# Products of ones on TensorE through the first node stage of a two-layer graph network

## What was changed

A new tile of ones in bf16 is filled by VectorE as the stage opens. TensorE then does sixteen products of these ones, 512 columns each, into a PSUM bank that nothing reads, and two more at the end of each iteration of its pipeline. The bank comes free because the results of `make_c` move into the second half of the two banks of `turn_x0`. The first of the sixteen waits for the ones alone; the wait for the bias comes behind the sixteen.

```diff
-        p_c = [ps(f"p_c{i}") for i in range(2)]
+        p_c = [p_x0[i][:, 256:512] for i in range(2)]
+        p_spare = ps("p_spare")
+        ones_b = sb("ones_b", [P, 512], BF16)
...
-        split = sem("n_split")
+        split, ones_ready = sem("n_split"), sem("n_ones_ready")
...
+            def keep_warm(times):
+
+                for _ in range(times):
+                    nc.tensor.matmul(p_spare[:, :], ones_b[:, 0:P], ones_b[:, :], start=True, stop=True)
...
+            pe.wait_ge(ones_ready, 1)
+            keep_warm(16)
             pe.wait_ge(made, 1)
-            pipeline(pe, NBLK, DEEP, [(1, product), (0, turn), (6, make_c), (5, turn_x0)])
+            pipeline(pe, NBLK, DEEP, [(1, product), (0, turn), (6, make_c), (5, turn_x0), (0, lambda s: keep_warm(2))])
...
+            V.memset(ones_b[:, :], 1.0).then_inc(ones_ready, 1)
             link(V.tensor_copy(part[:, 0, :, :], rows[0:3, NSB:NSB + 2, :]))
```

## The computation

```python
def _block(x, w, b, g, be):
    return jax.nn.relu(_ln(x @ w + b, g, be))
...
    flow_d2t = direction(row < col, ...)          # segment_sum over the edges of one direction
    flow_t2d = direction(row > col, ...)
    flow_total = jnp.concatenate([flow_t2d, flow_d2t], axis=1)
    upd = _block(flow_total, node_w, node_b, node_g, node_be)
    upd = upd + _block(xn, self_w, self_b, self_g, self_be)
    return jnp.concatenate([upd, x_split], axis=1)
...
x = _layernorm(x + _L0_gnn_ref(x, ...), axis=-1)
x = _layernorm(x + _L1_gnn_ref(x, ...), axis=-1)
```

## Baseline

| what | value |
|---|---|
| time, median of 3 runs | 5292.72 us (5280.61 to 5308.46) |
| the profiled execution's own time | 5294.4 us |
| its span | 5292.7 us |
| mean granted clock of TensorE over the span | 0.892 |
| first turn of the first node stage | at 2934.51 us |
| TensorE idle ahead of it, until the bias was made | 5.45 us |
| last product with the node weights | at 3102.2 us |

### Profiler output for the unedited kernel

How to read it: one execution, slowest core, us unless ns; L and a number is a source line. 1 busy time by engine, 2 the same in 40 slices (tenths; PEclk the granted TensorE clock), 3 DMA queues, 4 the chain that set the end, 5 groups by cost and what they waited for, 6 DMA issues and landing times. The chain is left out here.

```text
span 5292.7 us, 101099 instructions
## 1 busy us (share of the span) xinstructions
PE 4100.6 (77%) x23535; PEld 2723.7 (51%) x23536; DVE 4081.2 (77%) x9357; ACT 3114.1 (59%) x12311; POOL 3894.9 (74%) x3918
## 2 busy tenths in 40 slices
PE   1444444444999999999999877787877779999998
PEld 1333333333888888888888642232323234445444
DVE  6676676665888888888888557777777669999998
ACT  3111111113777777777777566666666558888887
POOL 2677777776887777777777247777777758888887
PEclk9677777776999999999999569999999989999998
DMA  8433343332333333333335123333333450000000
GB/s 300 140 114 113 116 122 114 113 116 84 102 100 95 99 100 93 100 97 95 99 99 70 38 93 104 109 105 109 104 109 105 118 47 5 5 4 4 4 4 4
DMA packets 272658, 470.30 MB, mean 89 GB/s; under 512 B 94695, under 2 KB 177754, under 8 KB 272298
## 3 DMA queue, kind: packets, MB, share of 16 engines
q0 software_dynamic: 115840, 243.64, 17.4%
q1 hardware_dynamic: 144454, 187.72, 12.1%
q10 hardware_dynamic: 12004, 34.83, 1.6%
HBM read 373.68 MB, written 92.28 MB: 88 GB/s over the span
## 5 line engine op out<-in xcount | busy, mean ns | idle before, releaser
L1086 POOL DMA_INDIRECT e_u<-u_table,e_rec x928 | 952.4, 1026 | 352.2 <-issue 271.1
L1757 PE MATMUL m_p_q<-m_q,m_onehot 128*128 128x512 f32 x1856 | 909.9, 639 | 305.8 <-DVE mix_sum L1802 252.0
L1695 POOL DMA_INDIRECT m_q<-x_table,m_rec x928 | 898.3, 968 | 298.6 <-issue 267.7
L727 POOL DMA_INDIRECT records<-b_stage,b_islot x832 | 847.3, 1018 | 317.9 <-issue 249.5
L1757 PEld LDWEIGHTS m_p_q<-m_q,m_onehot 128*128 128x128 f32 x1856 | 357.7, 202 | 857.2 <-issue 710.0
L2062 ACT ACTIVATE f_prod<-f_p_u,f_agg 128x64 f32<-128x64 f32 x3136 | 691.0, 430 | 131.5 <-PE f_p_u L1975 122.9
L1802 DVE TENSOR_TENSOR mix_sum<-mix_sum,m_p_q 128x512 f32 x928 | 636.2, 686 | 132.1 <-DVE mix_sum L1802 42.5
L750 ACT COPY b_stage<-b_features 128x256 f32<-128x256 f32 x208 | 84.3, 405 | 953.1 <-DMA records<-b_stage,b_islot 905.3
L1711 ACT ACTIVATE m_q<-m_q,m_rec 128x160 f32<-128x160 f32 x928 | 320.9, 416 | 396.3 <-DMA m_q<-x_table,m_rec 396.1
L1225 ACT ACTIVATE e_h_t<-e_p_turn,gb 128x512 f32<-128x512 f32 x464 | 335.3, 773 | 356.6 <-PE e_p_turn L1132 355.9
L1149 PE MATMUL e_p_v<-w,e_h_t 128*128 x3712 | 498.5, 290 | 0.0
(11 more groups left out here) (305 smaller groups left out, 9764.9 us busy)
## 6 DMA issues: line engine op xcount, KB each, us to landing
b_line_b<-edge_lines SPq DMA_DIRECT2D x52, 1024.0 KB
records<-b_pad_rec ACTq DMA_DIRECT2D x1, 33408.0 KB, 101.9
e_rec<-records SPq DMA_DIRECT2D x58, 576.0 KB
m_rec<-records SPq DMA_DIRECT2D x58, 576.0 KB
b_features<-in_edge_attr_dram SPq DMA_DIRECT2D x207, 128.0 KB
e_u<-u_table,e_rec POOLq DMA_INDIRECT x928
m_q<-x_table,m_rec POOLq DMA_INDIRECT x928
records<-b_stage,b_islot POOLq DMA_INDIRECT x832, 2.2
```

Source lines behind the costliest of these rows:

```text
L727: nc.gpsimd.indirect_dma_start(dram["rec"], bass.IndirectOffsetOnAxis(ap=islot[0:rows, r, j:j + 1], axis=0), stage[0:rows, r, j, :], None) ...
L1086: nc.gpsimd.indirect_dma_start(u[:, r, j, :], None, dram["u"], bass.IndirectOffsetOnAxis(ap=index[:, q, j, R_COL:R_COL + 1], axis=0)).then ...
L1695: nc.gpsimd.indirect_dma_start(q[:, r, j, 0:QROW], None, dram["x1"], bass.IndirectOffsetOnAxis(ap=index[:, g, j, R_COL:R_COL + 1], axis=0))\
L1757: nc.tensor.matmul(p_q[s.slot(SUMS) * T + j][:, :], onehot[:, s.slot(SUMS), j, :], q[:, r, j, Q_X:QEND], start=True, stop=True).then_inc(s ...
```

## Measured

Change in run time: -0.62%.

The kernel with the change takes 5256.79 us (5250.02 to 5277.43), the kernel before beside it 5289.81 us: 33 us less, a ratio of 0.9938 (95% interval 0.9916 to 0.996). The profiled execution spans 5260.0 us against 5292.7.

The account below looks back on a forecast made before the run. TensorE at the low clock was taken to bound the first node stage. 49 blocks falling from 3.46 to 2.4 us save 52 us, less about 3 for the opening, written as net 48: 5245 us, range 5224 to 5290.

Parts of the forecast that it names:

- TensorE at the low clock set the pace of the stage: First node stage: TensorE busy all 20.00 us at clock 0.50, a block 3.46 us; ScalarE works 2.05, VectorE 2.11.
- the sixteen products at the opening put the stage on the high clock: Opening of the first node stage: the dense run starts it at 2.4 GHz; two products in each block help hold it.
- The price: First node stage: opening run lasts 5 to 7 us but costs about 3; two products add 0.43 us per block.
- A block of 2.4 us: First node stage: each block falls from 3.46 to 2.4 us, so 49 blocks save 49 x 1.06 = 52 us.
- the 0.24 us for handoffs: Each block: allowance for handoffs between three nearly even engines, taking TensorE's 2.16 us to a block of 2.4.
- The way to the other side: First node stage: clock falls back to 0.50, each block pays 0.86 us, 42 in all, 5338 us; slower given 0.10.
- the moved results of the small product cost nothing: PSUM banks: moving a small product into another bank was said to cost nothing visible.

## Looking back

### Why the prediction came out as it did

The main cause of the 33 us: two products of ones in each block of 128 nodes keep TensorE at 2.4 GHz through the first node stage, where it ran at 1.2 before. The granted clock in the middle of the stage went from 0.50 to 1.00, and a block from 3.43 to 2.77 us. With the two products in each block and no opening run the kernel took 5266.84 us where the whole change, on the same chip, took 5267.17 and the kernel before 5295.76. With the sixteen of the opening alone the clock fell back and the time was that of the kernel before.

Point by point:

- *That TensorE at the low clock set the pace of the stage, so that the clock was worth most of the block:* right. Before, TensorE counted as busy for all of 20 us at a clock of 0.50 while VectorE and ScalarE had 12.69 and 11.37.
- *That the sixteen products at the opening put the stage on the high clock and the two per block only help to hold it:* wrong in its weights. The sixteen do raise the clock within their 5.68 us. Left alone, they lost it in the third block, and that kernel took 5295.53 us, a ratio of 1.0007 (0.9992 to 1.0022) to the kernel before. The two alone raise it too, during the second block. Of the two parts they are needed and they are enough; the sixteen are not needed. From the last sum of the edge stage to the last turn of this one, the kernel with the two alone took 142.9 us, the whole change 143.4 and 142.9 in two profiles, the kernel before 172.2. The prediction's two parts did work as it said in the change itself, but it gave the decisive one only a share in holding the clock.
- *The price, about 3 us for the opening and 0.43 us for two products at the high clock:* right for the sixteen and for the products themselves. The first turn came 2.75 us later. A pair of products at the high clock is listed with 0.59 us and a single one with 0.38, so they follow each other by 0.21, as forecast. What a block pays for them can be less. Right behind the opening a block lasts 2.04 us from turn to turn with the two (2937.26 to 2939.30 in the change) and 2.04 without them (2935.38 to 2937.42 with the sixteen alone), where TensorE waits 0.57 us for ScalarE's copy instead.
- *A block of 2.4 us, 52 us saved over 49 blocks:* this term failed. Blocks took 2.77 us on average, alternating in the middle between long ones of 3.05 to 3.32 and short ones of 2.40 to 2.56, and saved 31.7 us. (52 less 3 is also 49 and not the 48 that was written.) The forecast weighed TensorE, ScalarE and VectorE against each other and left out GpSimd, which is far from busy (7.81 of 20 us) but works in order: it waits for VectorE's result of the block five behind before it stages the next rows. At the low clock that delay lay under TensorE's own work, with no wait of TensorE for GpSimd in the middle of the stage. At the high one TensorE's turns waited 10.2 us in 100 for it. With GpSimd's two steps exchanged on top of the change, blocks took 2.40 us and the kernel 5244.08 us, 51 us below the kernel before. So the 2.4 came out for the three engines it was made from, though the 0.24 us for handoffs in it was a guess that no row gave, and the missing fourth cost 19.7 us of the stage (133.0 against 113.3 from the first to the last turn). The total of 5256.79 us against the 5245 forecast shows the same gap: 33 us saved where 48 were forecast.
- *The way to the other side, a clock that falls back while every block pays for two more products:* it did not come. The clock held 1.00 from the opening to the end of the turns. What fell back was the clock without the two per block.
- *That the moved results of the small product cost nothing:* it was not tried by itself. With the shared banks in place a block still reached 2.40 us, so no large cost hides there. Nor do the banks move the clock. With the sixteen alone it fell in the third block, at about 2941 us, and with the two alone it rose in the second. The first turn into these banks comes only after the fifth block, at 2948.80 with the sixteen alone.

The Trainium skill, on the page "TensorE: Matmul & The Clock Gate", in the section "What's actually happening", says that the low clock is the default and that recent activity releases it. The traces agree in kind: sixteen products in a row, or two more in each block, took the clock from 0.50 to 1.00. The same page of the Trainium skill, in the section "HAM oscillation — how this bites in real kernels", puts the abstract rule as avoiding long idle gaps. With the sixteen alone the clock fell though no wait listed between its products was above 0.57 us, so the measurement decides: the lack of long gaps did not hold it. Short gaps by themselves did not bring it down either, as the change held 1.00 through a wait of 1.20 us at 2948.82.

Three things are not settled: whether one product per block would do, whether other work than products of ones would, and what exactly the chip weighs. A busy share read from the records does not decide it. TensorE counted as busy throughout at 0.50 before, and for 17.50 of 20 us at 1.00 after.

### What to carry to other kernels

When a stage stands at a granted clock of 0.50 although TensorE counts as busy throughout, a little added dense work in each turn of the loop can more than pay for itself. Here it was 2 x 512 columns per block, for a block that went from 3.43 to 2.77 us. The burst at the start did not last here, so put the work into the loop, and check the clock in the middle of the stage. Before pricing a stage at a faster engine, follow each in-order engine's list of steps, those with low busy shares too: the order of two steps on GpSimd was worth 19.7 us at the high clock, and nothing that one run showed at the low one.

### What the runs showed of the hardware that was not expected

Busy time in the records and the granted clock part ways: 20.00 of 20.00 us busy at 0.50 in the kernel before, and with the sixteen products of the opening alone, the clock at 1.00 gave way within 3 blocks that each had one listed wait of 0.57 us. With the whole change it held 1.00 through 17 listed waits of up to 0.7 us in 100 us of the middle.

The same code can leave the low clock at different times in different executions. In the second node stage, which the change doesn't touch, a second profile of the change, taken beside the kernel with the two products per block alone, shows

```profile
4310.00:4340.00 30.00, 27.46 (x63) 13.15 (x61) 19.54 (x12) 21.29 (x98) 18.55 (x14) 0.56 0.00 0
4340.00:4370.00 30.00, 29.44 (x79) 15.81 (x77) 18.22 (x15) 16.89 (x76) 15.70 (x11) 0.59 0.01 4
```

while the first profile of the change shows

```profile
4310.00:4340.00 30.00, 27.86 (x107) 13.76 (x106) 28.25 (x19) 26.23 (x122) 25.06 (x16) 0.92 0.00 0
4340.00:4370.00 30.00, 26.44 (x103) 13.84 (x102) 27.13 (x22) 26.39 (x121) 23.66 (x19) 0.94 0.02 6
```

From the first to the last start of its large products that stage took 953.3 us in the one and 934.2 in the other. The chip is not the reason: on the chip of the 953.3 the kernel with the two products alone, with the same code in that stage, took 934.2. A single time of this kernel can therefore carry some 19 us that have nothing to do with an edit, more than half of the effect studied here.
